# Three edits in the preparation of a four-layer graph kernel: pair sums, edge masks, opening of the dense stage

**Trace summary.** How to read it: one execution, slowest core, us unless ns; L and a number is a source line. 1 busy time by engine, 2 the same in 40 slices (tenths; PEclk the granted TensorE clock), 3 DMA queues, 4 the chain that set the end, 5 groups by cost and what they waited for, 6 DMA issues and landing times. The chain is left out here.

```text
span 2426.0 us, 41645 instructions
## 1 busy us (share of the span) xinstructions
PE 1867.1 (77%) x11993; PEld 1353.8 (56%) x12000; DVE 1484.2 (61%) x3976; ACT 430.9 (18%) x839; POOL 1269.3 (52%) x1290
## 2 busy tenths in 40 slices
PE   6555599987866687777776877687777776999998
PEld 3242477651235586666556755575566554666665
DVE  8878677468877985586549743884478543122222
ACT  0130133057745000100010001000010002222221
POOL 2777777640027677477747774777656771000000
PEclk8555799988877899888888988797888786999999
DMA  3000000310001122122212221222114220000000
GB/s 124 2 1 2 12 9 10 117 41 0 1 20 41 47 54 53 43 52 53 54 44 52 53 53 43 52 53 53 44 51 156 53 54 18 0 0 0 0 0 11
DMA packets 56391, 92.49 MB, mean 38 GB/s; under 512 B 25917, under 2 KB 40361, under 8 KB 55498
## 3 DMA queue, kind: packets, MB, share of 16 engines
q0 software_dynamic: 40768, 63.28, 10.5%
q1 hardware_dynamic: 15498, 27.55, 3.2%
HBM read 75.38 MB, written 15.29 MB: 37 GB/s over the span
## 5 line engine op out<-in xcount | busy, mean ns | idle before, releaser
L1575 POOL DMA_INDIRECT arena<-node_rows,idx x894 | 854.7, 956 | 387.8 <-issue 199.9
L1423 PE MATMUL ps<-arena,scratch 128*128 128x145 f32 x3720 | 653.5, 330 | 180.1 <-DVE scratch L1527 86.7
L1423 PEld LDWEIGHTS ps<-arena,scratch 128*128 128x128 f32 x3720 | 562.7, 213 | 273.0 <-issue 266.0
L1527 DVE TENSOR_SCALAR scratch<-lane,rec,logits 128x128 f32<-128x128 f32 x1860 | 524.0, 362 | 281.3 <-PE ps L1423 276.0
L2061 PE MATMUL ps<-arena,h_sb 128*128 128x512 f32 (+1 forms) x720 | 256.5, 514 | 0.0
L506 POOL DMA_INDIRECT paired_edges<-attr_part,idx x167 | 175.4, 1050 | 87.3 <-issue 50.3
L692 POOL DMA_INDIRECT sorted_edges<-rec,idx x177 | 183.6, 1037 | 60.8 <-issue 53.3
L2061 PEld LDWEIGHTS ps<-arena,h_sb 128*128 128x128 f32 x720 | 136.3, 191 | 115.5 <-issue 115.3
L1380 PE MATMUL ps<-scratch,arena 128*128 128x80 bf16 x2880 | 156.3, 212 | 45.2 <-DVE scratch L1464 27.3
L1380 PEld LDWEIGHTS ps<-scratch,arena 128*128 x2880 | 139.4, 105 | 61.9 <-issue 54.9
L2147 DVE TENSOR_TENSOR arena<-ps,arena 128x512 f32<-128x512 f32 (+1 forms) x36 | 21.3, 592 | 227.7 <-PE ps L2061 227.7
(11 more groups left out here) (395 smaller groups left out, 2249.4 us busy)
## 6 DMA issues: line engine op xcount, KB each, us to landing
arena<-node_rows,idx POOLq DMA_INDIRECT x930
edge_counts<-arena SPq DMA_DIRECT2D x1, 6400.0 KB, 19.5
arena<-edge_counts SPq DMA_DIRECT2D x1, 6400.0 KB, 19.8
sorted_edges<-rec,idx POOLq DMA_INDIRECT x177
paired_edges<-attr_part,idx POOLq DMA_INDIRECT x167
node_rows<-h_sb SPq DMA_DIRECT2D x12, 192.0 KB, 2.0
sorted_edges<-rec SPq DMA_DIRECT2D x1, 2112.0 KB, 11.6
rec<-sorted_edges SPq DMA_DIRECT2D x1, 2112.0 KB, 7.8
```

The lines of the kernel that those rows point to most:

```text
L1423: mm = pe.matmul(g.ps[:, bass.ds(at + hd * g.HEAD, STEP)], hot[:, c % HOTS, hd, :], ring[:, c % SLOTS, :], start=False, stop=True, skip_gr ...
L1527: last = dve.tensor_scalar(hot[:, k, hd, :], g.lane[:], g.rec[:, ch, R_DLO:R_DLO + 1], lg[:, ch, hd:hd + 1], ALU.is_equal, ALU.mult)
L1575: pool.indirect_dma_start(ring[:, ch % SLOTS, 0:D], None, g.table, bass.IndirectOffsetOnAxis(ap=g.idx[:, 0, ch:ch + 1], axis=0)).then_inc( ...
```

**Starting point.**

| | before |
|---|---|
| median of 3 runs, us | 2426.54 (2425.66 to 2427.51) |
| the profiled execution's own time, us | 2427.81 |
| its span, us | 2426.0 |
| busy: PE / weight loads / DVE / ACT / POOL, us | 1867.1 / 1353.8 / 1484.2 / 430.9 / 1269.3 |
| mean granted TensorE clock | 0.848 of full speed |
| pair sums: first product, last product, us from the start | 281.8, 459.8 |
| layer 0 on W: first product of L1219 | 462.8 |
| n1's square root; opening of the dense stage | 511.9; 516.8 |
| first exponent of the dense stage | 546.0 |
| loads of layer 3 | from 2048.8 |

**Task.**

```python
h = jnp.maximum(_layernorm(x), 0.0)
# layer 0: weighted sum over edges, then a norm over the nodes
h = leaky(h @ W1) @ W2
xn = leaky(segment_sum(w * h[src], dst))          # edge_index[1] is dst, [0] is src in the source
out = graph_norm(h @ Wo + xn @ Wn) * gamma + beta
# layer 1: attention of 4 heads over the edges and self loops
key = (h @ W_w + W_b).reshape(n, 4, 32)
e = leaky_relu(s_dst[dst] + s_src[src] + a_b)
alpha = exp(e - segment_max(e, dst)[dst]); alpha = alpha / segment_sum(alpha, dst)[dst]
out = segment_sum(alpha[:, :, None] * key[src], dst)
# layer 2: five attention layers of 2 heads with edge attributes
# layer 3: 12 steps of
agg = segment_sum(h[src], dst) / deg
h = h + (tanh(gelu(agg @ W1 + b1) @ W2 + b2) - decay * h) * dt
```

**Modification.** In `pair_sums` the one-hot rows of weights and of sources lie side by side, and one product of 256 columns per chunk gives a block of W and a block of C. The PSUM places are 256 columns wide. C comes out the other way round, so its mask is made from it directly, by ten ScalarE instructions of one tile row, partly ahead of layer 0's first result; then C is turned in place, in 26 units (23 of two block pairs, 3 of diagonal blocks) in place of 25 units of four blocks. The last seven units are copied by ScalarE behind n1's square root. The counts are saved from within the dense stage, after the diagonal has had its ones added, and layer 3 takes the ones off again. In the dense stage the small product for the scores alone is gone: keys and scores come from one product of 136 columns, made after the first line, and VectorE takes four of the first head's ten maxima before it reads them. Some buffers have moved.

```diff
-        block1(g, block, node_norm(g, "n1", block))
+        block1(g, block, node_norm(g, "n1", block, g.turn_rest))
...
-    hot_d, hot_s, hot_w = (lot.take([P, 2, GROUP, P]) for _ in range(3))
+    hot_d = lot.take([P, 2, GROUP, P])
+    hot_ws = lot.take([P, 2, GROUP, 2, P])
...
-        sp.wait_ge(g.evicted, 4 * T)
-        sp.dma_start(g.counts_d, C.rearrange("p t n -> p (t n)")).then_inc(g.spilled, 16)
...
-            c.step(dve.tensor_tensor(hot_s[:, u], lanes, rec2[:, cols, 1].unsqueeze(2).broadcast_to(wide), ALU.is_equal))
+            dve.tensor_tensor(hot_ws[:, u, :, 1, :], lanes, rec2[:, cols, 1].unsqueeze(2).broadcast_to(wide),
+                              ALU.is_equal).then_inc(q["sources"], 1)
             dve.tensor_tensor(hot_d[:, u], lanes, rec2[:, cols, 0].unsqueeze(2).broadcast_to(wide), ALU.is_equal)
-            dve.tensor_tensor(hot_w[:, u], hot_s[:, u], rec2[:, cols, 2].unsqueeze(2).broadcast_to(wide),
+            dve.wait_ge(q["sources"], k + 1)
+            dve.tensor_tensor(hot_ws[:, u, :, 0, :], hot_ws[:, u, :, 1, :], rec2[:, cols, 2].unsqueeze(2).broadcast_to(wide),
                               ALU.mult).then_inc(q["hots"], 1)
...
-                pe.matmul(g.ps[:, bass.ds(at, P)], hot_d[:, u, k, :], hot_w[:, u, k, :], start=False, stop=True, skip_group_check=True)
-                pe.matmul(g.ps[:, bass.ds(at + HALF_ROW, P)], hot_s[:, u, k, :], hot_d[:, u, k, :], start=False, stop=True,
-                          skip_group_check=True).then_inc(q["summed"], 1)
+                pe.matmul(g.ps[:, bass.ds(at, 2 * P)], hot_d[:, u, k, :], hot_ws[:, u, k].rearrange("p k e -> p (k e)"),
+                          start=False, stop=True, skip_group_check=True).then_inc(q["summed"], 1)
...
+        if meanwhile:
+            meanwhile(act)
...
-    l1T, h2T = flat[:, 0:NP], flat[:, NP:2 * NP]
+    l1T, h2T = g.hT[:], g.scratch[:, g.scratch.shape[1] - NP:]
...
+    def unit(u):
+
+        if u < UNITS - len(quads):
+            return [two for pair in pairs[u * PER:(u + 1) * PER] for two in (pair[::-1], pair)]
+        return [(t, t) for t in quads[u - (UNITS - len(quads))]]
 
     def mark(pe, lo, hi):
 
         for u in range(lo, hi):
             if u >= 2:
-                pe.wait_ge(g.masked, u - 1)
-            for k in range(PER):
-                t, s = divmod(u * PER + k, T)
-                tr = pe.transpose(bank[6 + u % 2][:, k * P:(k + 1) * P], C[:, s, t * P:(t + 1) * P], g.ident[:])
+                pe.wait_ge(g.masked, T + u - 1)
+            for k, (t, s) in enumerate(unit(u)):
+                tr = pe.transpose(bank[6 + u % 2][:, k * P:(k + 1) * P], C[:, t, s * P:(s + 1) * P], g.ident[:])
             tr.then_inc(s_block, 1)
 
     def marked(act, lo, hi):
         for u in range(lo, hi):
             act.wait_ge(s_block, u + 1)
-            act.activation(mask[:, u * PER * P:(u + 1) * PER * P], bank[6 + u % 2], ACT.Relu, scale=-BIG,
-                           bias=g.far[:, 0:1]).then_inc(g.masked, 1)
+            blocks = unit(u)
+            if blocks[0][0] == blocks[0][1]:
+                at, step, n = blocks[0][0] * (NP + P), NP + P, len(blocks)
+                last = act.copy(whole[:, at:at + n * step].rearrange("p (k e) -> p k e", k=n)[:, :, 0:P],
+                                bank[6 + u % 2][:, 0:n * P].rearrange("p (k e) -> p k e", k=n))
+            for k in range(0, len(blocks) if blocks[0][0] != blocks[0][1] else 0, 2):
+                t, s = blocks[k + 1]
+                at, step = t * NP + s * P, (s - t) * (NP - P)
+                last = act.copy(whole[:, at:at + 2 * step].rearrange("p (k e) -> p k e", k=2)[:, :, 0:P],
+                                bank[6 + u % 2][:, k * P:(k + 2) * P].rearrange("p (k e) -> p k e", k=2))
+            last.then_inc(g.masked, 1)
+
+    def empty(act, lo, hi):
+        for t in range(lo, hi):
+            act.activation(g.no_edge[:, t, :], C[:, t, :], ACT.Relu, scale=-BIG, bias=g.far[:, 0:1]).then_inc(g.masked, 1)
...
+        act.wait_ge(g.evicted, 4 * T)
+        empty(act, FREE, T)
         for n, (p, q) in enumerate(halves(g)):
             act.wait_ge(s_sum, n + 1)
             act.activation(xnT[:, p:q], bank[n][:, 0:q - p], ACT.Copy, scale=0.01).then_inc(s_sc2, 1)
+        empty(act, 0, FREE)
+        act.wait_ge(g.masked, T)
         marked(act, 0, FIRST)
         act.wait_ge(s_sq, 1)
         act.activation(k[:, 4:5], k[:, 3:4], ACT.Sqrt).then_inc(s_std, 1)
-        marked(act, FIRST, g.BLOCKS)
+        marked(act, FIRST, LAST)
+
+    g.turn_rest = lambda act: marked(act, LAST, UNITS)
...
+    @block.sync
+    def _(sp):
+        sp.wait_ge(q["looped"], 1)
+        sp.dma_start(g.counts_d, C.rearrange("p t n -> p (t n)")).then_inc(g.spilled, 16)
...
-        pe.wait_ge(g.masked, g.BLOCKS)
-        for t in range(T):
-            mm = pe.matmul(bank[7][:, t * 2 * H:(t + 1) * 2 * H], g.hT[:, t * P:(t + 1) * P], g.w1x[:, D:D + 2 * H], start=True, stop=True)
-        mm.then_inc(q["small_scores"], 1)
...
-        for n, (p, e) in enumerate(halves(g)):
-            for t in range(p // P, e // P):
-                mm = pe.matmul(bank[n][:, t * P - p:t * P - p + P], g.hT[:, t * P:(t + 1) * P], g.w1x[:, 0:D], start=True, stop=True)
+        for n, p, e in trios:
+            for t in range(p, e):
+                mm = pe.matmul(bank[n][:, (t - p) * KEYED:(t - p + 1) * KEYED], g.hT[:, t * P:(t + 1) * P], g.w1x[:], start=True, stop=True)
...
-        dve.wait_ge(g.spilled, 16)
-        dve.wait_ge(g.masked, g.BLOCKS)
-        for t in range(T):
-            at = C[:, t, t * P:(t + 1) * P]
-            dve.tensor_tensor(at, at, g.ident[:], ALU.add)
-        dve.wait_ge(q["small_scores"], 1)
...
+        dve.wait_ge(g.masked, g.BLOCKS)
         for t in range(T):
+            at = C[:, t, t * P:(t + 1) * P]
+            last = dve.tensor_tensor(at, at, g.ident[:], ALU.add)
+        last.then_inc(q["looped"], 1)
+        AHEAD = 4
+        for t in range(AHEAD):
+            largest(0, t)
+        for n, p, e in trios:
+            dve.wait_ge(q["keys"], n + 1)
+            made = bank[n][:, 0:(e - p) * KEYED].rearrange("p (t w) -> p t w", w=KEYED)
+            dve.tensor_tensor(score[:, p:e], made[:, :, D:KEYED],
+                              g.bias1[:, D:KEYED].unsqueeze(1).broadcast_to([P, e - p, 2 * H]), ALU.add).then_inc(q["scored"], 1)
+            dve.tensor_tensor(keys[:, p:e, :, 0:F], made[:, :, 0:D].rearrange("p t (h f) -> p t h f", h=H),
+                              g.bias1[:, 0:D].rearrange("p (h f) -> p h f", h=H).unsqueeze(1).broadcast_to([P, e - p, H, F]),
+                              ALU.add).then_inc(q["keys_copied"], 1)
+        dve.wait_ge(q["scored"], len(trios))
+        for k, part in enumerate((0.8, 0.2)):
+            dve.tensor_scalar(parts[:, k], score[:, :, H:2 * H], part, None, ALU.mult).then_inc(q["parted"], 1)
+        c.step(dve.tensor_tensor(own.rearrange("p h t -> p t h"), score[:, :, 0:H], g.ab1[:].unsqueeze(1).broadcast_to([P, T, H]), ALU.add))
+        for t in range(AHEAD, T):
...
+            dve.wait_ge(g.counts_back, 16)
+            for t in range(T):
+                at = C[:, t, t * P:(t + 1) * P]
+                last = dve.tensor_tensor(at, at, g.ident[:], ALU.subtract)
+            c.step(last)
```

More of the change, by code:

```diff
@@ L432, in _ @@
         c.step(dve.scalar_tensor_tensor(ids[:, 2, :], ids[:, 0, :], -float(T // 2), rank, ALU.mult, ALU.add))
-        c.step(dve.scalar_tensor_tensor(ids[:, 3, :], ids[:, 1, :], float(g.REGION // P), ids[:, 2, :], ALU.mult, ALU.add))
+        c.step(dve.scalar_tensor_tensor(ids[:, 3, :], ids[:, 1, :], float(g.REGION // (2 * P)), ids[:, 2, :], ALU.mult, ALU.add))
         c.step(dve.scalar_tensor_tensor(ids[:, 1, :], ids[:, 3, :], 32.0, ids[:, 0, :], ALU.mult, ALU.add))
@@ L703, in pair_sums @@
     REGION, USED = g.REGION, 2 * HALF_ROW
-    assert USED <= REGION and REGION % 512 == 0 and 2 * REGION // P <= 32 and 2 * T < 32
-    names = ("loaded", "dve", "hots", "summed")
+    assert USED <= REGION and REGION % 512 == 0 and 2 * REGION // P <= 32 and 2 * T < 32 and T % 2 == 0
+    names = ("loaded", "sources", "hots", "summed")
     q = {n: g.sem(f"pairs_{n}") for n in names}
@@ L717, in _ @@
         sp.dma_start(rec2, g.pair_rows).then_inc(q["loaded"], 16)
-        sp.wait_ge(g.evicted, 4 * T)
-        sp.dma_start(g.counts_d, C.rearrange("p t n -> p (t n)")).then_inc(g.spilled, 16)
     @block.vector
     def _(dve):
-        c = Chain(dve, q["dve"])
         dve.wait_ge(q["loaded"], 16)
@@ L751, in _ @@
                 word = (pair >> 10) & 1023 if ch % 2 else pair & 1023
-                at = nc.s_assert_within((word & 992) << 2, 0, REGION + HALF_ROW - P,
-                                        skip_runtime_bounds_check_because="one of ten places of 128 columns in two regions")
+                at = nc.s_assert_within((word & 992) << 3, 0, REGION + USED - 2 * P,
```

(45 more changed lines are left out.)

**Forecast.** TensorE was taken to bound the pair sums before, VectorE after. Pair sums 34, masks and turning -3, dense opening +4, layer 3 -2 gave 33 us off 2426.5: 2394 us, range 2382 to 2407.

**Outcome.** Faster: a run takes 1.2% less time than it did.

The changed kernel takes 2395.0 us (median of 4 runs, 2392.1 to 2401.8) against 2426.3 us before (median of 4, 2425.7 to 2427.5): ratio 0.9878, interval 0.9864 to 0.9891, 31 us or 1.2% faster. The profiled execution spans 2393.5 us against 2426.0.

| stretch, us | before | after | difference |
|---|---|---|---|
| start to first pair product | 281.8 | 282.2 | +0.4 |
| to the start of the last clearing of a PSUM region (end of the pair sums) | 179.7 | 154.4 | -25.4 |
| to layer 0's square root | 37.6 | 36.5 | -1.0 |
| to n1's square root | 12.8 | 11.2 | -1.5 |
| to the first copy of the turned nodes | 3.2 | 6.0 | +2.8 |

What follows compares the result with a forecast made beforehand.

Steps and rivals of the forecast that it cites:

- the main cause: Pair sums: TensorE sets the pace; two records of 256 columns per chunk in place of four records save time on the path.
- that term: Pair sums: 34 us saved, all on the path, with the stage going from 178 us to 144 us.
- the pace of 2.15 us per group of four chunks: Pair sums: estimate with engine waits and address reading included, 144 us for the stage; VectorE's operations alone 133 us.
- TensorE was put at 0.43 us per chunk: Pair sums: two records of 256 columns at 0.215 us each, 115 us in all, leaving VectorE as the limit.
- the hand-overs: Pair sums: waits between TensorE and VectorE over two groups of buffers, counted within 2.15 us per group, no separate size.
- The reason given for the cost before: Pair sums before the change: the four records per chunk are as dear by their weight loads as by their columns.
- Masks and the turning of the count matrix C: Ahead of layer 0's square root: twelve units plus four mask rows make it 2 to 4 us later.
- Opening of the dense stage: Dense stage: loses its 4.4 us score product, but reading keys stands between VectorE's maxima; 3 to 4 us gained.
- Layer 3: Layer 3: taking the ones off C repeats ten operations on that stage's path, costing 2.1 us.
- The way to a slower end that was named: Pair sums: TensorE granted 1.2 GHz, 0.86 us per chunk, 52 us more, kernel about 2478 us; chance of slower 0.04.

**Why the prediction came out as it did.**

The forecast was 2394 us; 2395.0 was measured. The direction and the main cause held, but the sum is right by luck, because misses cancel: the pair sums gave 8.6 us less than forecast, the opening of the dense stage 3 to 4 more, the masks cost 0.3 us in the two traces where 2 to 4 were forecast, and layer 1 took 1.7 us less, which is within its scatter.

**Main cause: one product of 256 columns in place of two of 128 in the pair sums.** With the two products put back alone in the changed kernel it took 2420.8 us, against 2395.0 with the wide one; the stage was 179.4 us, 179.7 before and 154.4 after. That is 24 to 26 of the 31 us.

**The size of that term: 34 us were forecast, 25.4 measured.** The step that missed is the pace of 2.15 us per group of four chunks, 144 us for the stage; it was 2.28. Two things are in it. TensorE was put at 0.43 us per chunk, its columns alone, and VectorE was to be the limit; in fact TensorE takes 0.52 us per chunk even where VectorE hardly ever holds it up, and stays the slower of the two by a little. And the hand-overs were set too small: VectorE fills a buffer in 1.9 us, TensorE empties one in about 2.1, and with only two buffers the waits for each other, visible as 0.2 to 0.6 us of VectorE idle per group, stay in the loop. With a third buffer alone the changed kernel took 2383.0 us and the stage 141.4, or 2.08 us per group, where with two narrow products a third buffer gave 0.6 us.

**The reason given for the cost before: not borne out.** The forecast said that four records of 128 columns are as dear by their weight loads as by their columns. In the trace before, a load lasts 0.19 us but the records of a chunk start 0.11 us apart, no wider than their columns; the rest of a chunk's 0.66 us is a gap of about 0.2 us ahead of the next one. And with one small product added per chunk, a chunk took 1.28 us at the lower clock whether the added weights had 8 columns or 128. So what counts there is that a product more is issued, not the width of its weights. At full clock, that of the kernel before, one tiny product more per chunk cost 0.24 us; no run had 128 columns of added weights at that clock, and which part of TensorE charges the time stays open. The Trainium skill (TensorE: Matmul & The Clock Gate, section "LDWEIGHTS (loading the stationary operand)") has the load time follow the number of weight columns. The traces agree in the direction alone, 0.19 us for 128 columns at full clock and 0.09 for 8, far from in proportion; by that rule alone the 8-column weights would have made the shorter chunk, and at the lower clock they did not.

**Masks and the turning of the count matrix C: 2 to 4 us later were forecast; with the same clock under layer 0's products it is 0.6 to 1.7, and even that does not show in the two traces.** From the end of the pair sums to the first copy of the turned nodes it takes 53.5 us before and 53.8 after. But layer 0's first products ran at 0.54 of full speed before (462.8 to 466.0 us) and at 1.00 after (437.9 to 441.0), and its sixty products took 23.17 us before and 21.75 after: 1.4 us that are the clock's. With the old masks and turning, and only the score product of the dense stage left out, they too had the full clock, and the stretch is 52.1 us; with the new ones and the full clock it is 52.7 to 53.8 in four traces. Layer 0's square root came 13.5 us after the last scaled sum was read, against 13.1. The turning itself is no slower: a batch of four blocks takes 0.70 us from start to start with its two copies (0.6 us together), and took 0.72 before. The seven batches moved behind n1's square root cost 2.8 us there and made the stretch ahead of it 1.5 us shorter.

**Opening of the dense stage, from the first copy of the turned nodes to the first exponent: 3 to 4 us gained were forecast, 7.2 measured.** The forecast let VectorE's maxima end the opening; in the trace TensorE's score lines do, VectorE being done 0.4 us before them, so the reading of keys between the maxima costs nothing. The term also left out the clock. Before, the score product and the first of TensorE's score lines (six records over the 1280 node columns) both run at 0.50 of full speed (4.3 and 4.4 us from start to start); after, the line takes 2.25 us. With the score product alone left out of the kernel before, the opening fell from 30.9 to 25.4 us and the kernel took 2420.4 us, ratio 0.9982. With it alone put back in the changed kernel the opening rose from 23.7 to 27.6 us: 2.3 for the product and 1.6 for the line behind it, which in that trace ran at 0.50; the median rose by 1.6 us, within the noise. Why the line has the full clock in the changed kernel is not shown. The Trainium skill (TensorE: Matmul & The Clock Gate, section "Part 1: The HAM clock gate") says that the slow clock is the default and activity releases it. Granted clocks of 0.50 from 513.9 to 525.5 us before fit that as far as TensorE stood idle for 2.65 us just ahead of them; the pair sums with the added product of 128 columns do not, where TensorE was busy without a break and the clock stayed at 0.50.

**Layer 3: 2.1 us for taking the ones on the diagonal off again, as forecast.** From the first operation of its loads to the first product of its start it takes 10.5 us, 8.4 before.

**The way to a slower end that was named, the lower clock through the pair sums, did not come true for this change** (0.99 granted in the stage). It is real for its neighbours: with one small product more per chunk the stage ran at 0.50 to 350 us when the added weights had 8 columns, and to its end when they had 128.

**What to carry to other kernels.**

Where small float32 products share their weights, or can be turned so that they do, put their moving sides next to each other and make one wide product: here 268 products of 256 columns in place of 536 of 128 were worth 25 us with the columns unchanged. Then look again at who waits for whom: when two engines come to nearly the same pace, the number of buffers between them counts, and a third was worth half as much again as the step itself (13 us). A short product in front of a chain can be dearer than its own time, if the products behind it then run at the lower clock (2.3 us and 1.6 us more, in one trace here).

**What was not expected of the hardware.**

- A row that shows TensorE busy for 20.00 of 20 us can stand beside a granted clock of 0.50. With a product of 8 columns of weights added per chunk of the pair sums the clock was 0.50 until about 350 us and 1.00 from there with the same work; with 128 columns of weights it was 0.50 for the whole 342 us. A chunk took 1.28 us at the lower clock and 0.76 at the full one.
- In the dense opening with the score product put back, twenty records of 8 columns, at 0.98, were followed by a first line at 0.50, with TensorE busy throughout. The product is not needed for it: in the kernel before without it the line had 0.55.
- In the first profile of the kernel before, the granted clock was 0.50 from 60 to 240 us, in the second 1.00. The pair sums began at 281.8 and 282.7 us all the same: there TensorE was busy for about half of the time, VectorE for 81%, and the slower clock delayed nothing.
